# A wait of the load queue until six of eight state products are done, and sums of weight sizes put elsewhere on ScalarE

## The chip, the cores and the metric

One Trainium2 chip, all 8 of its cores. Each core computes one of the 8 sequences of the batch; the weights are the same for all, and no data passes between cores. The metric is the device time of the slowest core, in microseconds (us).

## What is computed

For each sequence the reference builds 192 rows of length 512 from a state space kernel, sets 128 text rows behind them (320 rows of 512), and runs one transformer block over them:

```
K = 2 * real(sum_n C[h,n] * exp(dtA[h,n] * l)),  l = 0..511        # h = 192 heads, n = 64 states
h = concat(K, txt)                                                 # 320 x 512
h = h + Attention(layernorm(h))       # 32 query heads, 8 key heads, 16 wide; Wq, Wk, Wv, Wo, bo
h = h + FFN(layernorm(h))             # down(silu(gate(x)) * up(x)), 2048 wide
qlinear(x, w):  ws = mean(|w|) + 1e-5;      wq = clip(round(w / ws), -1, 1)
                xs = max(|x|)/127 + 1e-5;   xq = clip(round(x / xs), -128, 127)
                y = (xq @ wq.T) * xs * ws
```

What matters here: each of the three FFN weights (gate, up, down; 4 MB each) must be read whole for its mean of absolute values before any of it can be rounded.

## The kernel before

Each engine has its own written order of instructions; semaphores join them. There is no planner.

**Loads.** SyncE (SP, `def _(sp)`) issues every DMA in one order: parameters, constants, four pieces of w_gate with the text behind the first, wk, wq, wv, four pieces of w_up (line 344), wo and bo (345, 346), the `spreads` matrices (349, once the state tables are built), four pieces of w_down (`load_down`, 357, each into a slot of w_gate's raw pieces once that piece is rounded: `s_w1[0]`, `s_gp`), and then the *stacks* (`stack`, 363): copies of the split queries that the later score matmuls read, and the *shifts* (`shifts`, 370) of each key head. What stands behind a wait of SP waits too.

**State products.** The 192 rows come in 8 chunks. VectorE makes two factors for each chunk (line 293, a ring of four buffers: chunk k needs the products of chunk k-4 done), GpSimd makes the time factors (1058) and, for chunks 3 to 6, the sum of the two factors (1064). TensorE multiplies them in matmuls of 128x32 by 128x16 (428): 48 for chunks 0 to 2 and 7, 24 for the others, each in two passes, with one weight load each; `s_k` counts the chunks. The products are copied to SBUF (304), turned by 16 transposes (438) and copied into rows by ScalarE (854 to 856) and VectorE. Then TensorE projects the text rows (445), and after the layer norm and its transposes (462, 466) the state rows.

**Weight sizes.** ScalarE sums absolute values: `abs_sum` (810) a whole piece of w_gate or w_up at once, `down_abs_sum` (819) a quarter of a piece of w_down. `totals` (1231) on VectorE adds the parts, `total` (402) on TensorE adds over the partitions, `scales` (1235, 1237) gives the scale and its inverse. w_gate is rounded by ScalarE (829, one piece) and GpSimd (1069), w_up by GpSimd (1085), w_down by GpSimd (1090); VectorE clips all twelve pieces behind the score loop (1247), four ahead of `normalise(2)`, eight ahead of `normalise(3)`.

**Attention.** Keys and queries are split into three bf16 parts (`part1`, `rest1`, `part2`, `part3`: lines 869, 1299, 873, 1303) and spread by head (`spread`, 492; `copy_spread`, 877). The loop over `r` runs 40 units: `rows` (514) gives scores for the row maxima (1317), every 5 units (a group, one key head) the maxima are turned (533) and become shifts (1324, 1326); ten units later (n = r - 10) `scores` (548, 552), exponentials on ScalarE (929), the weighted values (570, 573), their copies (910), `normalise` (1338, 1340) and the turned outputs (594). The total and scale of w_down stand in that loop at the group `SCALE_DOWN - 1`, and its last parts in ScalarE's units.

Of the kernel before, what the change touches and what calls it, by code (L numbers as in the profile page):

```python
# [65 lines left out]
SCALE_DOWN = 5  # L66
# [3 lines left out]
ABS_EARLY = (4, 6)  # L70
# [52 lines left out]
def program(nc, I, out):  # L123
    ctx = ExitStack()
    with ctx:
# [204 lines left out]
        with nc.Block() as block:  # L330
            @block.sync
            def _(sp):
# [10 lines left out]
                for r in range(PIECES):  # L343
                    sp.dma_start(raw_slot[4 + r], I["w_up"][r]).then_inc(s_raw[4 + r], 16)
                sp.dma_start(wo, I["wo"]).then_inc(s_wo, 16)
                sp.dma_start(bias[:], I["bo"]).then_inc(s_bo, 16)
                sp.wait_ge(s_a2, 1)
                sp.wait_ge(s_bd, 2)
# [23 lines left out]
                for r in DOWN_ORDER:  # L372
                    load_down(r)
                for part in range(3):
                    stack(2, part)
# [19 lines left out]
            def _(pe):  # L395
# [61 lines left out]
                pe.wait_ge(s_ws, 1)  # L457
                total(1, 2, bank[6])
# [9 lines left out]
                project(3, TEXT)  # L468
                pe.wait_ge(s_xT, 3)
# [294 lines left out]
            def _(act):  # L764
# [39 lines left out]
                def abs_sum(m, r, junk):  # L804

                    slot = 4 * m + r
                    act.wait_ge(s_raw[slot], 16)
                    if m == 1 and r:
                        act.wait_ge(s_abs, (1, PIECES + 1, PIECES + 2)[r - 1])
                    A(junk, raw_slot[slot], ACT.Abs, accum_out=acc[:, m, r:r + 1]).then_inc(s_abs, 1)  # L810
# [14 lines left out]
                def round_weights(m, r):  # L825

                    act.wait_ge(s_ws, m + 1)
                    act.wait_ge(s_abs, 2 * PIECES)
                    A(q_piece[m][r].bitcast(I16), raw_slot[4 * (m % 2) + r], ACT.Copy, scale=inv[:, m:m + 1]).then_inc(s_w1[m], 1)
# [14 lines left out]
                abs_sum(1, 3, q_piece[0][0])  # L844
# [15 lines left out]
                down_abs_sums((0, ABS_EARLY[0]))  # L860
# [23 lines left out]
                down_abs_sums(ABS_EARLY)  # L884
# [8 lines left out]
                for i in (3, 4, 5):  # L893
                    copy_spread(i)
                part1(3)
                copy_spread(6)
                part2(3)
                for i in (7, 8, 9, 10):
                    copy_spread(i)
                part1(4)  # L900
                copy_spread(11)
                part2(4)
# [14 lines left out]
                for n in range(ALL + 3):  # L917
                    if n < ALL:
                        g, u = divmod(n, GU)
                        p = g // 2  # L920
                        if n == UNITS:

                            act.wait_ge(s_up, PIECES)
                        if n % UNITS == 0 and p >= 2:
                            act.wait_ge(s_av, 2 * (p - 1))
                        for h in range(2):
                            act.wait_ge(s_sc, 2 * n + h + 1)
                            dst = pr[p % 2][:, 2 * (g % 2) + u // 2, 2 * (u % 2) + h, :] if u < 4 else pr[p % 2][:, 4, 2 * (g % 2) + h, :]
                            A(dst, bank[h][:, 0:SEQ], ACT.Exp).then_inc(s_e, 1)  # L929
                    if n in (0, 1):  # L930
                        copy_spread(14 + n)
                    if n == VALUES_AT + 3 - LAG:
                        copy_values()
                    if 2 <= n < 2 + ABS_PARTS * PIECES - ABS_EARLY[1]:
                        down_abs_sum(ABS_EARLY[1] + n - 2)
                    for todo in after.get(n, ()):
                        copy_outputs(*todo)
# [193 lines left out]
            def _(dve):  # L1131
# [136 lines left out]
                totals(1)  # L1268
# [23 lines left out]

                scales(1, 2, bank[6])
# [296 lines left out]
```

## Time and profile before

Runs of the kernel: 192.66, 193.51, 194.68 us (median 193.51). The profiled execution took 193.55 us.

| | |
|---|---|
| time of the profiled execution | 193.55 us |
| span of its slowest core (6) | 191.7 us; the eight cores 188.2 to 191.7 |
| busy: TensorE, VectorE, ScalarE, GpSimd | 72%, 67%, 65%, 30% |
| chain of waits, by engine | TensorE 58%, ScalarE 18%, issue 10%, VectorE 6%, GpSimd 4%, DMA 2% |
| sum over a piece of w_gate or w_up (810), a quarter piece of w_down (819) | 1.9 us, 0.63 us |
| GpSimd idle ahead of line 1085 | 24.9 us |
| sizes of loads, KB each | w_gate, w_up, w_down 4 x 1024; wq, wo 1024; spreads 1152; wk, wv, txt, bo 256; parameters 384 and 288; constants 67; one copy of a stack 80 (six to a stack) |

How to read it: times are from the span's start. An engine's share is an average over stages with different limits; the chain of waits, followed back from the last instruction, tells which engine set the end in which stage. "issue" in a chain or behind an idle time means that the engine waited for nothing that the profile shows.

### The profile page before, as it was taken

The page shows a single profiled execution, that of the slowest core. Times are in us where ns is not written, and L with a number is a line of the kernel's source. Part 1 is how long each engine was busy: PE and PEld are TensorE (multiplying, and loading weights), DVE is VectorE, ACT ScalarE, POOL GpSimd, SP SyncE. Part 2 cuts the span into 40 slices and gives each one's busy share as a digit, 9 for nine tenths or more (in the row PEclk, how much of TensorE's full clock was granted, in tenths as well). Part 3 has the DMA queues.
Part 4 walks back from the last instruction along what each step waited for, and adds up shares of the span by engine and source line. Part 5 has one row for each costly group of instructions (what it writes and reads, how often), then busy time and mean ns, then how long its engine had stood idle before and what let it go on. Part 6 is the DMA issues. An engine that isn't in the chain of part 4 may idle for free.

```text
span 191.7 us, 3671 instructions; the slowest of 8 cores (188.2 to 191.7 us)
## 1 busy us (share of the span) xinstructions
PE 138.8 (72%) x1418; PEld 80.8 (42%) x1418; DVE 129.1 (67%) x269; ACT 125.4 (65%) x251; POOL 58.5 (30%) x68
## 2 busy tenths in 40 slices
PE   0004002723869989969999899899998999899970
PEld 0003002723759967636633533434334444345540
DVE  1999999974335156964566977965674848887730
ACT  3999999992656554476899657666455147688500
POOL 2002099995561800000780097000000422211000
PEclk9999999999999999996999999999999999999997
DMA  6999999994079923034000100000000000000020
GB/s 173 238 316 304 323 368 309 332 318 140 7 238 268 313 77 86 4 86 120 1 6 2 28 3 5 0 1 5 0 0 0 0 3 0 0 0 3 0 109 27
DMA packets 6594, 20.19 MB, mean 105 GB/s; under 512 B 1010, under 2 KB 3570, under 8 KB 4658
## 3 DMA queue, kind: packets, MB, share of 16 engines
q1 hardware_dynamic: 6578, 19.97, 34.1%
q8 instruction: 11, 0.18, 0.5%
q14 instruction: 5, 0.04, 0.1%
HBM read 17.67 MB, written 0.66 MB: 96 GB/s over the span
## 4 chain that ended last, share of the span: by engine, by line
PE 58%; ACT 18%; issue 10%; DVE 6%; POOL 4%; DMA 2%; POOLq 0%; DVEq 0%; ACTq 0%
PE banks L428 6%; PE banks L600 6%; PE banks L445 6%; PE banks L514 6%; PE banks L548 5%; PE banks L570 5%; PE banks L694 3%; PE banks L715 3%; ACT work L781 3%; PE banks L492 3%; PE banks L573 2%; PE banks L552 2%; PE banks L698 2%; POOL work L1052 2%; DMA quantised_weights<-params 2%
## 5 line engine op out<-in xcount | busy, mean ns | idle before, releaser
L1317 DVE TENSOR_REDUCE maxima<-banks 128x2 f32<-128x640 f32 x40 | 32.7, 819 | 11.7 <-PE banks L514 11.3
L929 ACT ACTIVATE raw_weights<-banks 128x320 f32<-128x320 f32 x40 | 15.9, 441 | 9.3 <-PE banks L548 6.1
L929 ACT ACTIVATE work<-banks 128x320 f32<-128x320 f32 x40 | 16.8, 438 | 6.9 <-PE banks L548 4.7
L548 PE MATMUL banks<-work 98*128 98x320 bf16 x64 | 18.9, 311 | 2.2 <-ACT work L929 1.4
L428 PE MATMUL banks<-work 128*32 128x16 f32 x576 | 11.5, 215 | 10.2 <-issue 8.6
L514 PE MATMUL banks<-work 96*128 96x320 bf16 x80 | 18.1, 309 | 0.6 <-ACT work L877 0.5
L293 DVE TENSOR_TENSOR work<-work,banks 128x768 f32<-128x768 f32 x16 | 14.2, 943 | 4.1 <-PE banks L428 4.1
L428 PEld LDWEIGHTS banks<-work 128*32 128x32 f32 x576 | 11.0, 156 | 11.0 <-issue 8.9
L1085 POOL TENSOR_SCALAR quantised_weights<-raw_weights,inverse_weight_scales 128x2048 int16<-128x2048 f32 x4 | 7.8, 1973 | 24.9 <-DMA work<-quantised_weights 24.9
L810 ACT ACTIVATE quantised_weights<-raw_weights 128x2048 bf16<-128x2048 f32 x8 | 15.2, 1916 | 0.0
L694 PE MATMUL banks<-quantised_weights,raw_weights 128*128 128x512 bf16 x64 | 14.6, 379 | 0.6 <-DVE work L1435 0.5
L445 PE MATMUL banks<-quantised_weights,attention_weights 128*128 128x128 f32 (+2 forms) x72 | 14.8, 365 | 0.0
L407 PE MATMUL banks<-constants 128*128 128x128 f32 x8 | 2.0, 438 | 16.2 <-DVE moments L1181 16.2
L548 PEld LDWEIGHTS banks<-work 98*128 98x128 bf16 x64 | 6.1, 98 | 16.3 <-ACT work L929 6.2
L445 PEld LDWEIGHTS banks<-quantised_weights,attention_weights 128*128 128x128 f32 x72 | 12.6, 238 | 0.1
L600 PE MATMUL banks<-attention_weights,raw_weights 128*128 128x512 f32 x24 | 12.0, 609 | 0.0
L1095 POOL TENSOR_SCALAR row_scalars<-row_scalars 128x1 f32<-128x1 f32 x3 | 0.7, 226 | 36.8 <-DVE row_scalars L1388 36.8
L1090 POOL TENSOR_SCALAR quantised_weights<-raw_weights,inverse_weight_scales 128x2048 int16<-128x2048 f32 x4 | 7.8, 1972 | 10.6 <-DVE inverse_weight_scales L1237 10.6
L819 ACT ACTIVATE quantised_weights<-raw_weights 128x512 bf16<-128x512 f32 x16 | 10.0, 628 | 0.6 <-DMA raw_weights<-w_down 0.6
L945 ACT ACTIVATE raw_weights<-banks,row_scalars 128x512 f32<-128x512 f32 x10 | 6.8, 682 | 5.5 <-PE banks L694 4.7
L415 PE MATMUL banks<-constants,work 128*128 128x128 f32 x4 | 1.1, 431 | 12.3 <-DVE work L1251 12.3
L1435 DVE SCALAR_TENSOR_TENSOR work<-banks,row_scalars,raw_weights 128x512 f32<-128x512 f32 x10 | 7.5, 746 | 3.6 <-ACT raw_weights L945 3.3
(236 smaller groups left out, 320.2 us busy)
## 6 DMA issues: line engine op xcount, KB each, us to landing
raw_weights<-w_gate SPq DMA_DIRECT2D x4, 1024.0 KB, 13.2
raw_weights<-w_up SPq DMA_DIRECT2D x4, 1024.0 KB, 25.7
raw_weights<-w_down SPq DMA_DIRECT2D x4, 1024.0 KB, 10.4
quantised_weights<-spreads SPq DMA_DIRECT2D x1, 1152.0 KB, 15.9
attention_weights<-wq SPq DMA_DIRECT2D x1, 1024.0 KB, 19.2
attention_weights<-wo SPq DMA_DIRECT2D x1, 1024.0 KB, 31.5
work<-work SPq DMA_DIRECT2D x12, 80.0 KB, 2.9
out<-raw_weights SPq DMA_DIRECT2D x2, 256.0 KB
```

Of the source, the lines that this page charges most:

```text
L293: return tt(SF[k % RING][u].rearrange("p g (j a q) -> p (g j) a q", j=HJ, a=NP), (cosq, sinq)[u][:, c, :].unsqueeze(2).to_broadcast(shape) ...
L428: ins = mm(kernel_bank(k)[NA * j:NA * j + NA, i, :], SF[k % RING][u][:, i, NA * j:NA * j + NA], T[:, HJ * (CH * k + i) + j, :], start=(u = ...
L445: ins = mm(bank[PROJ[n]][:, tokens], w, xT[:, c, tokens], start=(c == 0), stop=(c == FC - 1))
L514: ins = mm(bank[R0 + 2 * (r % 2) + k][:, 0:SEQ], qsf[p][0:KR, 128 * t:128 * t + 128], ks[0:KR, 2 * p + t // 10, :], start=True, stop=True)
L548: ins = mm(o, ks[0:KR + 2, g, 128 * (u // 2):128 * (u // 2) + 128], qs[g // 2][0:KR + 2, GRP * (g % 2) + 2 * (u % 2) + h, :], start=True, ...
L570: ins = mm(o, vt[:, ch, g, :], pr[p % 2][:, 2 * gp + ch, j, :], start=(ch == 0), stop=False)
L600: return mm(bank[OUTB[t]], a, wo[:, pair, :], start=(pair == 0), stop=(pair == PAIRS - 1))
L694: ins = mm(bank[b[n % 2]], xqT[t % 2][:, c, :], w[:, c, 512 * n:512 * n + 512], start=(c == 0), stop=(c == FC - 1))
L810: A(junk, raw_slot[slot], ACT.Abs, accum_out=acc[:, m, r:r + 1]).then_inc(s_abs, 1)
L819: A(q_piece[2][3][:, cut], raw_slot[piece][:, cut], ACT.Abs, accum_out=acc[:, 2, k:k + 1]).then_inc(s_abs, 1)
L929: A(dst, bank[h][:, 0:SEQ], ACT.Exp).then_inc(s_e, 1)
L1317: v.reduce_max(mx[:, 2 * r:2 * r + 2], ps[:, k:k + 2, 0:SEQ], axis=AX.X).then_inc(s_mr, 1)
```

## The change

SP waits for the sixth chunk ahead of the last piece of w_up; wo and bo go behind w_down. The wait for the state tables ahead of `spreads` goes, as the new one implies it. On ScalarE the last sum over w_up moves behind the copied rows and writes its unread output to another place; the six w_down parts ahead of the splits go, five stand between the copies of the spread heads, and eleven at the units of `ABS_AT`. `totals(1)` and `total(1, 2)` move behind the normalised rows and `project(3, TEXT)`. The scale of w_down moves from group 4 to group 7 of the loop. No amount of work changes.

```diff
-SCALE_DOWN = 5
+SCALE_DOWN = 8
-ABS_EARLY = (4, 6)
+ABS_EARLY = 5
+ABS_AT = (2, 3, 4, 6, 8, 10, 16, 18, 20, 26, 28)
+UP_AHEAD = 3
@@ sync
                 for r in range(PIECES):
+                    if r == UP_AHEAD:
+                        sp.wait_ge(s_k, CHUNKS - 2)
                     sp.dma_start(raw_slot[4 + r], I["w_up"][r]).then_inc(s_raw[4 + r], 16)
-                sp.dma_start(wo, I["wo"]).then_inc(s_wo, 16)
-                sp.dma_start(bias[:], I["bo"]).then_inc(s_bo, 16)
-                sp.wait_ge(s_a2, 1)
-                sp.wait_ge(s_bd, 2)
                 sp.dma_start(spreads, I["spreads"]).then_inc(s_sel, 16)
...
                 for r in DOWN_ORDER:
                     load_down(r)
+                sp.dma_start(wo, I["wo"]).then_inc(s_wo, 16)
+                sp.dma_start(bias[:], I["bo"]).then_inc(s_bo, 16)
                 for part in range(3):
                     stack(2, part)
@@ tensor
                 project(2, TEXT)
-                pe.wait_ge(s_ws, 1)
-                total(1, 2, bank[6])
...
                 project(3, TEXT)
+                pe.wait_ge(s_ws, 1)
+                total(1, 2, bank[6])
                 pe.wait_ge(s_xT, 3)
@@ scalar
-                        act.wait_ge(s_abs, (1, PIECES + 1, PIECES + 2)[r - 1])
+                        act.wait_ge(s_abs, (1, PIECES + 1, PIECES + 3)[r - 1])
...
-                    act.wait_ge(s_abs, 2 * PIECES)
+                    act.wait_ge(s_abs, PIECES + 2)
...
                 copy_kernel(nc.scalar.copy, 0, 4).then_inc(s_kc, 1)
-                abs_sum(1, 3, q_piece[0][0])
                 act.wait_ge(s_k, CHUNKS - 1)
...
                 rows_out(0, 2)
                 rows_out(2, 1)
-                down_abs_sums((0, ABS_EARLY[0]))
+                abs_sum(1, 3, q_piece[2][3])
...
-                down_abs_sums(ABS_EARLY)
                 part1(0)
...
                 for i in (3, 4, 5):
                     copy_spread(i)
+                down_abs_sum(0)
                 part1(3)
                 copy_spread(6)
                 part2(3)
-                for i in (7, 8, 9, 10):
+                for i in (7, 8):
                     copy_spread(i)
+                down_abs_sum(1)
+                copy_spread(9)
+                down_abs_sum(2)
+                copy_spread(10)
+                down_abs_sum(3)
                 part1(4)
                 copy_spread(11)
+                down_abs_sum(4)
                 part2(4)
...
-                    if 2 <= n < 2 + ABS_PARTS * PIECES - ABS_EARLY[1]:
-                        down_abs_sum(ABS_EARLY[1] + n - 2)
+                    if n in ABS_AT:
+                        down_abs_sum(ABS_EARLY + ABS_AT.index(n))
@@ vector
                 copy_kernel(v.tensor_copy, CHUNKS - 1, 1).then_inc(s_kd, 1)
-                totals(1)
...
                 ts(xb[0:64, 1, :], H0[0:64, 1, :], mv[0:64, 2, 0:1], rs[0:64, 2:3], ALU.subtract, ALU.mult).then_inc(s_xb, 1)
+                totals(1)
                 scales(1, 2, bank[6])
```

## Rows read from the trace of the kernel before

**Rows 1.** Spans of the cores and the clock granted to TensorE.
```profile
core 0: 189.0 us, clock 0.986
...
core 6: 191.7 us, clock 0.985
core 7: 190.1 us, clock 0.979
```

**Rows 2.** TensorE's timeline, core 6: start, length, instructions, idle time before.
```profile
33.25 3.93 PE L428 MATMUL banks<-work 128*32 128x16 f32 x206 [1.65 <-POOL work L1058]
41.83 2.48 PE L428 MATMUL banks<-work 128*32 128x16 f32 x128 [4.65 <-issue]
47.38 1.17 PE L428 MATMUL banks<-work 128*32 128x16 f32 x50 [3.07 <-issue]
...
51.44 2.32 PE L428 MATMUL banks<-work 128*32 128x16 f32 x118 [0.87 <-issue]
54.25 1.62 PE L438 MATMUL banks<-constants,quantised_weights 96*64 96x96 f32 x9 [0.48 <-DVE quantised_weights L304]
56.95 1.33 PE L438 MATMUL banks<-constants,quantised_weights 96*64 96x96 f32 x7 [1.08 <-issue]
58.07 5.29 PE L445 MATMUL banks<-quantised_weights,attention_weights 128*128 128x128 f32 x24
```

**Rows 3.** DMA of core 6, of 37.19 to 41.83, then 48 to 51.44.
```profile
DMA packets 279, 1.46 MB, mean 314 GB/s; under 512 B 35, under 2 KB 35, under 8 KB 127
...
q8 instruction: 1, 0.02, 1.8%
...
DMA packets 1, 0.02 MB, mean 5 GB/s; under 512 B 0, under 2 KB 0, under 8 KB 0
```

**Rows 4.** TensorE's timeline of core 5 around its third gap.
```profile
46.22 1.17 PE L428 MATMUL banks<-work 128*32 128x16 f32 x50 [3.34 <-issue]
...
49.74 2.33 PE L428 MATMUL banks<-work 128*32 128x16 f32 x118 [0.32 <-issue]
```

**Rows 5.** Stretches, core 6: busy time by engine, granted clock, DMA share, GB/s.
```profile
0.00:34.80 34.80, 4.71 (x100) 4.07 (x103) 29.97 (x73) 31.51 (x47) 13.34 (x18) 1.00 0.95 291
...
57.00:63.30 6.30, 6.30 (x33) 6.30 (x34) 3.19 (x10) 3.34 (x11) 1.40 (x3) 1.00 0.99 272
```

**Rows 6.** Timelines of VectorE and of GpSimd, core 6, around the last factors.
```profile
38.28 3.53 DVE L293 TENSOR_TENSOR work<-work,banks 128x768 f32<-128x768 f32 x4
...
45.52 1.80 POOL L1064 TENSOR_TENSOR work<-work 128x768 f32<-128x768 f32 x1 [1.70 <-DVE work L293]
```

**Rows 7.** TensorE's timeline of core 0, the text projections.
```profile
56.12 3.48 PE L445 MATMUL banks<-quantised_weights,attention_weights 128*128 128x128 f32 x24
```

**Rows 8.** TensorE's timeline of core 6, first rows that read a stack.
```profile
83.81 0.43 PE L514 MATMUL banks<-work 96*128 96x320 bf16 x2
```

**Rows 9.** ScalarE's timeline, core 6, at two of its idle times.
```profile
66.79 0.44 ACT L869 ACTIVATE work<-banks 128x320 bf16<-128x320 f32 x1 [0.69 <-PE banks L445]
...
78.51 0.42 ACT L877 CAST work<-banks 96x320 bf16<-96x320 f32 x1 [0.63 <-PE banks L492]
```

**Rows 10.** VectorE's timeline, core 6, where it makes the shifts of a group.
```profile
103.45 0.28 DVE L1324 TENSOR_SCALAR attention_weights<-banks 10x128 bf16<-10x128 f32 x1 [0.34 <-PE banks L533]
...
110.46 0.26 DVE L1324 TENSOR_SCALAR attention_weights<-banks 10x128 bf16<-10x128 f32 x1
...
117.16 0.28 DVE L1324 TENSOR_SCALAR attention_weights<-banks 10x128 bf16<-10x128 f32 x1 [0.34 <-PE banks L533]
...
131.36 0.28 DVE L1324 TENSOR_SCALAR attention_weights<-banks 10x128 bf16<-10x128 f32 x1 [2.46 <-PE banks L533]
```

**Rows 11.** Timelines of GpSimd and VectorE, core 6, the weights' rounding and clips.
```profile
110.64 7.81 POOL L1090 TENSOR_SCALAR quantised_weights<-raw_weights,inverse_weight_scales 128x2048 int16<-128x2048 f32 x4 [10.62 <-DVE inverse_weight_scales L1237]
...
137.85 4.90 DVE L1247 TENSOR_SCALAR quantised_weights<-quantised_weights 128x2048 bf16<-128x2048 int16 x8
145.38 0.21 DVE L1338 RECIPROCAL inverse_sums<-banks 128x8 f32<-128x8 f32 x1 [2.63 <-PE banks L585]
```

## The prediction, made before the changed kernel was timed

> **What bounds the kernel now.** I read the spans first: core 6 is the slowest with 191.7 us, core 0 takes 189.0 [rows 1]. The profiled execution took 193.55 us, 1.85 us more than that span, and stands at the median of the runs (193.51), so the sums below are made on the span and 1.85 us is added. The chain of waits puts 10% of the span on "issue", so I read TensorE's own timeline next, around the state products (line 428) [rows 2]. The reader is to see three gaps inside one loop of small matmuls, 4.65, 3.07 and 0.87 us, then 1.08 us inside the transposes of line 438, each with "issue" as its end: no tensor was late. Between the first two gaps stand 128 matmuls in 2.48 us, and as many weight loads go with them: some 256 instructions. The DMA view of those gaps gives the cause [rows 3]: in the first gap one packet of 0.02 MB of an instruction queue moves among 278 data packets at 314 GB/s; ahead of the third it moves alone. TensorE runs out of instructions, and a block of them comes by DMA through the engines that load the weights. The distance from one restart to the next is one round trip of such a block: 41.83 to 47.38 = 5.55 us with loads in flight, 47.38 to 51.44 = 4.06 us without [rows 2], and 46.22 to 49.74 = 3.52 us on core 5 [rows 4]. Calling the distance a trip is an inference: it supposes that a block is asked for when the one before it starts to run.
>
> The Trainium skill, "Runtime: NRT & Kernel Launch", section "Instruction fetch mechanics", says that instructions arrive in blocks of 256 (16 KiB) over a DMA queue of the sequencer's own, which fits these rows; it also says that the cost of crossing a block is mostly hidden. By that second rule the gaps are not fetches and a pause of the loads earns nothing (193.5 us, the third rival); the gap of 4.65 us speaks against it.
>
> **The pause of the loads.** SP now sends three pieces of w_up, waits until six of the eight chunks are done, and then sends the last piece and everything behind it. What goes ahead of the pause is 9,699 KB by the DMA issue sizes, 9.93 MB; at the 291 GB/s of the first 34.8 us [rows 5] it is in by 34.1 to 34.8 us. Today data still flow at 314 GB/s through the first gap [rows 3].
>
> Step by step on the slowest core. The first block that was late was asked for 128 matmuls before the gap. At 3.93 us for 206 matmuls that is 2.44 us, so at 37.19 - 2.44 = 34.75 us, just as the loads would now end. The quiet trip is bounded by the two rows: 3.5 and 4.06 us. With 4.06, restarts fall at 38.8, 42.9 and 46.9; with 3.52 at 38.3, 41.8 and 45.3. The last run of 2.33 us [rows 2] then ends at 49.3 or at 47.6, where it ends at 53.8 now.
>
> A second limit is the data. VectorE makes factors 4 and 5 until 41.81 in two pairs of 1.8 us, the pair of chunk 6 could follow at once, to 43.6, and GpSimd's sum (1.80 us) takes it to about 45.6 [rows 6]. So chunk 6 cannot start before 45.6 and the products cannot end before about 48.2. The products end 4.5 to 5.6 us earlier. I take 4.8, nearer the slow trip, because the slowest core had that one.
>
> **What gives some back.** The block behind the last run is asked for at about 46.6, and by then w_up's last piece and the spreads flow (sent at about 44.5, when chunk 5 is done). That trip is a loaded one, 5.5 us (51.44 to 56.95 [rows 2]), while TensorE reaches the boundary 4.4 us after its restart (51.44 to 55.87). So every core gets a gap of about 1.1 us there. Behind it the 24 text projections may also run slow: 5.29 us on core 6 after its gap, 3.48 us on core 0 without one [rows 2, 7]. Core 6 already pays both, so its own sum gets nothing added (bounds -1.1, no gap at all, and +1.1, one twice as long). A core like core 0 gets 1.1 to 2.9 us less than its shift, but starts 2.7 us below core 6, so it ends level with core 6 at most.
>
> **The queue behind the pause.** Behind SP's wait stand w_up's last piece, spreads (1,152 KB), w_down, now wo and bo, and the stacks. Together that is 7,552 KB (7.73 MB), then 480 KB for the first stack. At the 272 GB/s of a loaded stretch [rows 5] 8.2 MB from 46 us are in at 76. The stack's reader is line 514 at 83.81, 79.0 after the shift [rows 8]: covered by 3 us, and if that cover goes each microsecond of lateness is one lost. w_up's last piece lands near 50 (46 and 1.05 MB at 291 GB/s); its sum on ScalarE now runs behind the copies of the transposed rows, which end today with line 438 at 58.3, then near 53.5: covered by 3 us. bo lands near 75; GpSimd's three bias adds wait for it with nothing behind them but the rounding at line 1085, ahead of which it idles 24.9 us by the page. SP's issues are the same in number.
>
> **Sums over w_up and w_down on ScalarE.** The last w_up sum (1.9 us) moves to the place of four w_down parts of 0.63 us (2.5 us together), which it doesn't fill: 0. The two parts that stood ahead of the splits of the keys were followed by 0.69 us of idle time until the projection was there (line 869 at 66.79 [rows 9]): 0, bounds 0 and -0.3. The total of w_up (two small matmuls and a reduction of VectorE) only changes its place. Five parts of 0.62 us go between stack copies, where gaps are about as long: 0.63 us ahead of line 877 at 78.51 [rows 9]. I take +0.1, bounds 0 and +0.6 (each gap missed by 0.1). Eleven parts instead of ten go among the units, spread to unit 28. Five units take 7.01 us with the last parts and the total of w_down in them, and 6.70 without [rows 10], so a crowded block costs 0.3. One is relieved and one is loaded: 0, bounds -0.5 and +0.5.
>
> **The down scale at group 8.** Total, scale and reciprocal move from unit step 26 to 41, where VectorE idles 2.46 us [rows 10]: 0, bounds -0.3 (the relief at 26) and +0.3. GpSimd's rounding of w_down, 7.81 us, then starts at about 131.7 instead of 110.64 and ends at 139.5 on today's clock. VectorE's clips of it are the last four of the twelve, from 140.3, and behind the clips it idles 2.63 us until 145.38 [rows 11]. No row shows a VectorE clip beside GpSimd's rounding. Bounds: nothing, or each of eight clips of 0.61 us holds GpSimd up for its length, 4.9 us, end 144.4, last clip at 145.0, still in time for 145.38. I take 0 and keep +0.5.
>
> **Sum.** 191.7 - 4.8 + 0.1 = 187.0 us span; with 1.85 us the time is 188.85. I forecast **188.8 us**, 2.4% below the median. Its own range is 187.5 to 190.3, from the two trips and the bounds above.
>
> **Rivals.**
> *Everything is relieved.* The fourth block also comes within 4.4 us, as on core 0, and the projections stay near 3.5 us. Then core 6 gains 5.4 + 1.1 + 1.8 and core 7 (190.1 us), whose only share is 5.4, ends last at 184.7: 186.5 us. Against it: the moved loads are in flight just then. Chance 0.14.
>
> *The pause comes too late.* The tail of the third piece still holds up the first block (a loaded trip, here 5.8 us, to 40.5), and the next two are quiet: 44.3, 48.1, end 50.4. That gives 3.4 instead of 4.8: 190.2 us. For it: the two times, 34.75 and 34.8, coincide. Chance 0.17.
>
> *The gaps are not a matter of the loads*, so the change does not do what it says. The trips stay, what moves is hidden: 193.5 us. Against it are the two lengths of trip. Chance 0.08.
>
> *The queue behind the pause is late.* Stacks and first shifts stand in order behind 7.7 MB. They are in time down to 8.2 MB in 33 us, 250 GB/s, and the whole gain is gone when they come 4.7 us late, at 218 GB/s. At 200 GB/s they land at 87, eight microseconds late: 196.8 us. For it: 272 GB/s is not far above 250. Against it: the first 34.8 us ran at 291. Chance 0.05, most of it slower.
>
> The forecast keeps 0.56. The range that holds the time 8 times in 10 takes in the full relief and the late pause: 186.5 to 191.3. A measurement of this kernel cannot tell less than about 1% (1.9 us) from no change. Faster by more than 1%: 0.56 + 0.14 + 0.13 of the late pause = 0.83. Within 1%: 0.08 + 0.04 = 0.12. Slower: 0.05.
>
> **What the changed profile would show.** Step one: DMA idle between 35 and 46 us, restarts of line 428 at about 38.8, 42.9 and 46.9, the first copy of line 304 on VectorE near 49. Step two: a gap of 1 us inside line 438 on most cores. Step three: no idle time that ends in a stack's DMA ahead of line 514. Step four: gaps of ScalarE between stack copies filled, with no more of it in the chain of waits there. Step five: GpSimd at line 1090 until about 135, and VectorE still waiting for TensorE ahead of line 1338. The prediction is wrong if the first gap stays at 4.6 us with DMA idle, or if a new wait for DMA or for GpSimd stands in the chain.

## Result: slower, by one per cent

The changed kernel takes 196.79 us (median of 15 runs, 193.72 to 197.72). Run beside it, the kernel before has a median of 194.68 us (15 runs), which includes some runs disturbed by something outside the kernel; the ratio, taken without them, is 1.010, 95% interval 1.006 to 1.014, so about 1.9 us slower. The forecast was 188.8 us and faster. The profiled execution of the changed kernel took 196.18 us.

The spans of its cores and the clock granted to TensorE, which answer to [rows 1] (core 6 is the slowest, core 7 the fastest):

```profile
core 0: 193.5 us, clock 0.972
...
core 2: 190.6 us, clock 0.998
...
core 6: 194.4 us, clock 0.967
core 7: 189.1 us, clock 0.979
```

Core 6 is the slowest in both profiles, and its events, in us, make the ledger:

| event on core 6 | before | after | after - before |
|---|---|---|---|
| first transpose of the products (438, now 441) | 54.25 | 48.86 | -5.4 |
| last moments of the state rows (VectorE) | 60.49 | 58.91 | -1.6 |
| shift of group 1 | 79.38 | 77.42 | -2.0 |
| shift of group 8 | 131.36 | 129.35 | -2.0 |
| first row normalised for the FFN (1396, now 1404) | 148.91 | 151.51 | +2.6 |
| span | 191.7 | 194.4 | +2.7 |

The products gain 5.4 us. Between the first transpose and the last moments 3.8 us go back, and between group 8 and the first normalised row another 4.6. The same two stretches stand out on all cores (means of eight, us): products -4.7, transposes to moments +3.0 (5.4 to 8.5), group 8 to first normalised row +3.2 (17.5 to 20.7). All else together is +1.2, of which 0.8 lie between the first spread copy and group 3. There the granted clock falls to half near 85 us, for 3.4 or 6.8 us, on five cores of the kernel before and on seven of the changed one. Without a fall this stretch takes 25.2 to 25.5 us, with one of 3.4 us about 26.7, with one of 6.8 us 27.7 to 28.0. Whether the change makes these falls more frequent is not shown.

**First stretch: TensorE's fourth block of instructions.** TensorE's timeline of the changed kernel, core 6 (start, length, instructions, idle time before and what ended it), answers to [rows 2]:

```profile
37.61 1.68 PE L431 MATMUL banks<-work 128*32 128x16 f32 x82 [0.55 <-issue]
40.27 1.36 PE L431 MATMUL banks<-work 128*32 128x16 f32 x48 [0.98 <-POOL work L1072]
...
45.62 2.76 PE L431 MATMUL banks<-work 128*32 128x16 f32 x144 [0.72 <-POOL work L1072]
48.86 1.62 PE L441 MATMUL banks<-constants,quantised_weights 96*64 96x96 f32 x9 [0.48 <-DVE quantised_weights L306]
55.36 1.33 PE L441 MATMUL banks<-constants,quantised_weights 96*64 96x96 f32 x7 [4.88 <-issue]
56.48 3.91 PE L448 MATMUL banks<-quantised_weights,attention_weights 128*128 128x128 f32 x24
```

The three gaps of 4.65, 3.07 and 0.87 us are one of 0.55; from there on the products wait for GpSimd's sums of factors (line 1072). But inside the transposes, where 1.08 us stood, there are 4.88 us that end in "issue". The other cores have 1.60 to 4.62 us there. SP's issues on the same core:

```profile
44.94 0.33 SPq L349 DMA_DIRECT2D raw_weights<-w_up  x1
45.31 0.43 SPq L350 DMA_DIRECT2D quantised_weights<-spreads  x1
47.58 4.23 SPq L358 DMA_DIRECT2D raw_weights<-w_down  x4
```

The DMA view of core 6 from 46.1 to 52.9, then from 52.9 to 55.4:

```profile
DMA packets 181, 1.39 MB, mean 204 GB/s; under 512 B 16, under 2 KB 16, under 8 KB 16
...
q1 hardware_dynamic: 181, 1.39, 77.3%
...
q1 hardware_dynamic: 80, 0.72, 99.2%
q8 instruction: 1, 0.02, 2.8%
```

In the first 6.8 us no packet of the instruction queue moves, only data of the resumed loads. The block's packet starts at 52.91 and TensorE restarts 2.45 us later. The blocks before it have their packets at 35.24, 38.65 and 43.11. Counted from the restart at 37.61, the next block began 128 matmuls on, near 41.3 (46 matmuls into the row at 40.27, where cores 0, 1, 2 and 4 have a short gap of their own). The one after it began near 46.1, 26 matmuls into the row at 45.62 (where a kernel of experiment 3 is late with it, its row breaks off at 26). So the packets of 38.65 and 43.11 came 1.0 and 1.8 us behind the start of the block before, and the one of 52.91 came 6.8 behind it: some 5 us late. The first data of the resumed loads move at 47.15, and 1.4 MB of them go ahead of the packet. On all eight cores it is so: 1.3 to 1.6 MB of data go first, and the packet comes 3.7 to 6.8 us behind the request. That a block is asked for when the one before it starts is still the prediction's inference; these counts fit it.

**Second stretch: clips on VectorE beside roundings on GpSimd.** Timelines of VectorE and GpSimd on core 6, changed kernel, answering to [rows 10, 11]:

```profile
129.64 0.28 DVE L1334 SCALAR_TENSOR_TENSOR attention_weights<-banks,attention_weights 10x128 bf16<-10x128 f32 x1
129.85 5.69 DVE L1255 TENSOR_SCALAR quantised_weights<-quantised_weights 128x2048 bf16<-128x2048 int16 x4
135.47 0.19 DVE L1346 RECIPROCAL inverse_sums<-banks 128x8 f32<-128x8 f32 x1
...
137.61 6.39 DVE L1255 TENSOR_SCALAR quantised_weights<-quantised_weights 128x2048 bf16<-128x2048 int16 x8
...
129.53 9.72 POOL L1098 TENSOR_SCALAR quantised_weights<-raw_weights,inverse_weight_scales 128x2048 int16<-128x2048 f32 x4 [32.03 <-DVE inverse_weight_scales L1245]
```

The first four clips took 2.48 us in the kernel before:

```profile
131.88 2.48 DVE L1247 TENSOR_SCALAR quantised_weights<-quantised_weights 128x2048 bf16<-128x2048 int16 x4
```

Now they take 5.69, and `normalise(2)` behind them starts late. They do not wait for data: these four are w_gate's pieces, rounded before the last load of w_down could be issued at 51.48, while GpSimd now rounds w_down. GpSimd's four roundings, 7.81 us before, take 9.72. The groups of instructions of two short windows (129.8 to 130.0, then 134.5 to 134.7; busy us, mean ns of one) show single instructions of the two engines side by side:

```profile
L1255 DVE TENSOR_SCALAR quantised_weights<-quantised_weights 128x2048 bf16<-128x2048 int16 x1 | 2.2, 2198 | 0.0
L1098 POOL TENSOR_SCALAR quantised_weights<-raw_weights,inverse_weight_scales 128x2048 int16<-128x2048 f32 x1 | 2.0, 1974 | 32.0 <-DVE inverse_weight_scales L1245 32.0
...
L1098 POOL TENSOR_SCALAR quantised_weights<-raw_weights,inverse_weight_scales 128x2048 int16<-128x2048 f32 x1 | 2.9, 2917 | 0.0
L1255 DVE TENSOR_SCALAR quantised_weights<-quantised_weights 128x2048 bf16<-128x2048 int16 x1 | 2.4, 2380 | 0.0
```

A clip of 0.6 us that starts 0.3 us after a rounding takes 2198 ns: the rounding, not lengthened, runs to 131.50, and the clip ends 0.55 us behind it. A rounding that meets clips is lengthened to 2917 ns. The chain of waits of core 6 goes through exactly this:

```profile
129.64 0.28 DVE attention_weights L1334
129.92 5.62 DVE quantised_weights L1255 x4
135.54 0.13 DVE inverse_sums L1346
...
137.75 1.30 PE banks L573 x8
```

The Trainium skill, "SBUF — State Buffer", section "Who interferes with whom", has the rule: VectorE in a two-port mode and GpSimd share a pair of ports, and "Whoever issues first gets the shared pair for the whole instruction; the other fully blocks". The trace agrees: 2198 ns is close to the rest of a 1974 ns rounding (1.65 us) plus one clip (0.61).

What the late `normalise(2)` costs is seen on TensorE, core 6 and then core 2:

```profile
136.04 0.33 PE L597 MATMUL banks<-constants,attention_weights 128*128 128x128 f32 x1 [1.32 <-DVE attention_weights L1348]
...
137.75 1.30 PE L573 MATMUL banks<-raw_weights,work 128*32 128x320 f32 x8 [0.28 <-DVE raw_weights L1358]
```

```profile
135.12 0.33 PE L597 MATMUL banks<-constants,attention_weights 128*128 128x128 f32 x1 [1.31 <-DVE attention_weights L1348]
...
136.82 0.74 PE L573 MATMUL banks<-raw_weights,work 128*32 128x320 f32 x8 [0.37 <-DVE raw_weights L1358]
```

Both wait 1.3 us. On core 2 eight matmuls then take 0.74 us as before, and the stretch from group 8 to the first normalised row takes 19.3 us, 1.8 more than the 17.5 before. On core 6 the same eight take 1.30 us: from 137.2 the granted clock is half for 6.8 us, and the stretch takes 22.2. The stretches of these windows on core 6 (busy time by engine, granted clock before the DMA share):

```profile
37.61:45.62 8.01, 5.63 (x228) 5.20 (x228) 7.77 (x12) 6.70 (x9) 7.51 (x6) 1.00 0.02 4
...
128.00:136.70 8.70, 7.09 (x39) 2.98 (x37) 7.48 (x13) 4.20 (x11) 7.17 (x3) 1.00 0.01 2
136.70:146.00 9.30, 9.02 (x58) 2.50 (x62) 6.97 (x11) 3.38 (x9) 2.55 (x2) 0.63 0.00 0
```

The first of them also shows the pause: DMA share 0.02. The last shows the clock, 0.63 as a mean, 2.4 GHz falling to 1.2 for most of it. Six of the eight cores have such a fall in this stretch, of 3.4 or 6.8 us; cores 1 and 2 have none, and 19.3 us both. So the clips cost 1.8 us alone and up to 4.6 with the clock.

### The profile page after: what moved, and what is told of

Same layout as the page of the kernel before. It is cut to its first block, busy times and chain, and to the rows that moved or that the text cites. A ratio compares the mean times of both kernels' runs of the same rounds, so it can differ in the third digit from the quotient of the medians.

```text
span 194.4 us, 3670 instructions; the slowest of 8 cores (189.1 to 194.4 us)
## 1 busy us (share of the span) xinstructions
PE 141.2 (73%) x1418; PEld 80.2 (41%) x1418; DVE 133.9 (69%) x269; ACT 125.3 (64%) x251; POOL 60.7 (31%) x68
## 4 chain that ended last, share of the span: by engine, by line
PE 48%; DVE 28%; issue 8%; ACT 7%; POOL 5%; DMA 2%; DVEq 0%; POOLq 0%; ACTq 0%
PE banks L573 6%; PE banks L517 5%; PE banks L551 5%; PE banks L603 5%; DVE work L295 4%; POOL work L1072 3%; DVE quantised_weights L1255 3%; PE banks L697 3%; PE banks L718 3%; PE banks L576 3%; PE banks L448 3%; PE banks L479 2%; PE banks L701 2%; PE banks L555 2%; DMA quantised_weights<-params 2%
## 5 line engine op out<-in xcount | busy, mean ns | idle before, releaser
L551 PE MATMUL banks<-work 98*128 98x320 bf16 x64 | 19.4, 322 | 2.0 <-ACT work L937 1.4
L1098 POOL TENSOR_SCALAR quantised_weights<-raw_weights,inverse_weight_scales 128x2048 int16<-128x2048 f32 x4 | 9.7, 2446 | 32.0 <-DVE inverse_weight_scales L1245 32.0
L448 PE MATMUL banks<-quantised_weights,attention_weights 128*128 128x128 f32 (+2 forms) x72 | 13.6, 338 | 0.0
L603 PE MATMUL banks<-attention_weights,raw_weights 128*128 128x512 f32 x24 | 13.0, 650 | 0.0
L1255 DVE TENSOR_SCALAR quantised_weights<-quantised_weights 128x2048 bf16<-128x2048 int16 x12 | 12.1, 1071 | 0.0
L448 PEld LDWEIGHTS banks<-quantised_weights,attention_weights 128*128 128x128 f32 x72 | 11.3, 212 | 0.1
L1093 POOL TENSOR_SCALAR quantised_weights<-raw_weights,inverse_weight_scales 128x2048 int16<-128x2048 f32 x4 | 7.8, 1976 | 11.3 <-DMA work<-quantised_weights 11.3
## 6 DMA issues: line engine op xcount, KB each, us to landing
attention_weights<-wq SPq DMA_DIRECT2D x1, 1024.0 KB, 18.8
```

Source lines behind the costliest of these rows:

```text
L448: ins = mm(bank[PROJ[n]][:, tokens], w, xT[:, c, tokens], start=(c == 0), stop=(c == FC - 1))
L551: ins = mm(o, ks[0:KR + 2, g, 128 * (u // 2):128 * (u // 2) + 128], qs[g // 2][0:KR + 2, GRP * (g % 2) + 2 * (u % 2) + h, :], start=True, ...
L603: return mm(bank[OUTB[t]], a, wo[:, pair, :], start=(pair == 0), stop=(pair == PAIRS - 1))
L1255: ts(q_piece[m][r], q_piece[m][r].bitcast(I16), -1.0, 1.0, ALU.max, ALU.min).then_inc(s_w2, 1)
```

## Experiments

Theory A: the down scale at group 8 puts clips beside roundings, and the late `normalise(2)` costs the larger part. Theory B: the loads that resume at 45 us hold up the fourth block and cost the rest. Rivals: the moved sums on ScalarE, or the queue behind the pause, make the loss. The means below are over the eight cores of each profile; "products" is the start of the first transpose.

**1. The scale alone, on the kernel before; the changed kernel without it; and with the first four clips elsewhere.** With the scale back at group 5 its sums must be done by then, so eleven of them stand at units 2 to 12 in a_scale5 and in all that are built on it.

```diff
# b_scale8, against before
-SCALE_DOWN = 5
+SCALE_DOWN = 8
# a_scale5, against after
-SCALE_DOWN = 8
+SCALE_DOWN = 5
-ABS_AT = (2, 3, 4, 6, 8, 10, 16, 18, 20, 26, 28)
+ABS_AT = (2, 3, 4, 5, 6, 7, 8, 9, 10, 11, 12)
# a_tail0, against after: all twelve clips behind normalise(2)
-TAIL_CLIPS = 4
+TAIL_CLIPS = 0
```

b_scale8: 

> The kernel before with SCALE_DOWN = 8 alone. Theory A (VectorE's first four clips run beside GpSimd's rounding of w_down and each waits for a whole rounding, and where TensorE idles for it the granted clock falls): the four clips take about 5.7 us instead of 2.48, GpSimd's four roundings 9.7 instead of 7.8, the stretch from the last shift (131.4 before) to the first centred row (148.9) grows from 17.5 us to 19.3 where the clock stays and to 20.7-22.2 where it falls; time 195.5 to 198. Rival (the loss of the changed kernel comes from ScalarE's sums at late units or from the front): clips 0.62 us each, stretch 17.5 to 17.8, time 193.5 to 193.9.

a_scale5: 

> The changed kernel with SCALE_DOWN = 5 again and the eleven sums over w_down at units 2 to 12, so that w_down is rounded in the middle of the loop; pause and front as changed. Theory A: the products still end near 49, the last shift stands near 129.4 on the slowest core (131.4 before), the stretch behind it is 17.5 us again, time 191.3 to 192. Rival (the sums between the stack copies and among the units take the gain): time 193 or more, with the last shift near 131.

a_tail0: 

> The changed kernel with TAIL_CLIPS = 0: all twelve clips stand behind normalise(2), none ahead of it. Theory A: VectorE reaches normalise(2) at once, TensorE doesn't wait there and the clock does not fall near 137; GpSimd's four roundings take 7.9 us and end near 137.5, twelve clips of 0.62 us take 7.5 us behind 135, the stretch from the last shift to the first centred row is 17.5 to 18.5 us; time 191.3 to 192.5. Rival (w_down's rounding is simply late and the clips wait for its data): stretch still above 19 us, time above 194.

Measured against before (192.58 us beside these runs): b_scale8 1.016 (1.013 to 1.020), a_scale5 1.0035 (1.0005 to 1.0066), a_tail0 1.010 (1.006 to 1.014). The scale alone makes the kernel before 3.1 us slower, as theory A had it; the other two are slower than their expectations under it (193.17 us for a_scale5, 194.62 for a_tail0). VectorE and GpSimd of b_scale8's slowest core (4):

```profile
131.62 5.69 DVE L1247 TENSOR_SCALAR quantised_weights<-quantised_weights 128x2048 bf16<-128x2048 int16 x4
...
131.29 9.72 POOL L1090 TENSOR_SCALAR quantised_weights<-raw_weights,inverse_weight_scales 128x2048 int16<-128x2048 f32 x4 [33.55 <-DVE inverse_weight_scales L1237]
```

The two durations are the changed kernel's, to the hundredth. The stretch behind group 8 takes 19.3 us on six cores, and 20.7 and 22.2 on the two whose clock falls there. In a_scale5 the stretch from group 8 is back at 17.5 us on every core. In a_tail0 no clip stands beside the first roundings, GpSimd is at its old 7.81 us, and the wait has moved, as core 3 shows (VectorE, then GpSimd):

```profile
133.95 0.21 DVE L1346 RECIPROCAL inverse_sums<-banks 128x8 f32<-128x8 f32 x1 [1.82 <-PE banks L588]
...
137.77 8.94 DVE L1255 TENSOR_SCALAR quantised_weights<-quantised_weights 128x2048 bf16<-128x2048 int16 x12
146.63 0.20 DVE L1346 RECIPROCAL inverse_sums<-banks 128x8 f32<-128x8 f32 x1
...
131.74 7.81 POOL L1098 TENSOR_SCALAR quantised_weights<-raw_weights,inverse_weight_scales 128x2048 int16<-128x2048 f32 x4 [33.36 <-DVE inverse_weight_scales L1245]
```

`normalise(2)` is in time (VectorE idles 1.82 us ahead of it), but twelve clips take 8.94 us where 4.90 and 2.63 of idle stood [rows 11], so `normalise(3)` is late; the stretch is 18.8 us on the mean. Theory A holds, and moving the clips is no cure. What is left without the scale, a_scale5, is still not faster than before. Its fourth gap, 1.6 to 4.1 us, is theory B's part, and its eleven sums in a row have a share of 0.6 us (experiment 6).

**2. The pause taken out.** wo and bo stay behind w_down, the sums stay where the change put them, the scale is at group 5.

```diff
# a5_nopause, against a_scale5
-                    if r == UP_AHEAD:
-                        sp.wait_ge(s_k, CHUNKS - 2)
...
+                sp.wait_ge(s_a2, 1)
+                sp.wait_ge(s_bd, 2)
                 sp.dma_start(spreads, I["spreads"]).then_inc(s_sel, 16)
```

> a_scale5 without the pause: SP sends all four pieces of w_up and the spreads at once, wo and bo stay behind w_down. Theory B (blocks of instructions wait behind the loads' packets): gaps of some 4 and 3 us inside the state products return, the products end near 53, time 193 to 194.5. Rival (the products gain from wo, bo and the sum over w_up being out of the way, not from the pause): with 2.3 MB less in flight after 42 us the second gap is gone, products end near 50.5, time 191.5 to 192.5.

Measured beside a_scale5: 0.998 (0.994 to 1.002). The interval only just overlaps a_scale5's, and the profiles agree in sign: mean span 187.5 us against 188.4. Products come at 51.3 instead of 49.1 us, transposes to moments take 5.0 instead of 8.3. So the pause as placed takes 2.2 us off the products and puts 3.4 into the transposes. Of the two expectations the rival's came out: the first gap is back (3.57 to 4.38 us), but the second, 3.07 us on core 6 of the kernel before, is 1.36 there with wo and bo out of the way. Experiment 5 takes that up. SP and TensorE, core 6 of a5_nopause:

```profile
49.15 4.22 SPq L357 DMA_DIRECT2D raw_weights<-w_down  x4
...
48.14 2.33 PE L430 MATMUL banks<-work 128*32 128x16 f32 x118 [0.32 <-issue]
50.94 2.74 PE L440 MATMUL banks<-constants,quantised_weights 96*64 96x96 f32 x16 [0.48 <-DVE quantised_weights L306]
```

Here too megabytes of w_down are issued about when the fourth block is asked for, but at 49.15, behind the restart at 48.14 instead of ahead of it; the block's packet moves at 49.34, and there is no fourth gap on any core. What is in the queues first matters, but half a microsecond behind the restart is not always enough. The profiles of before, a5_nopause, b_wobo and a5_nopause5 have 32 cores. On 16 of them w_down is issued 1.0 us behind the restart, and none has a fourth gap. On the other 16 it is issued 0.4 to 0.75 us behind, and seven have one, of 0.3 to 1.6 us (cores 3, 4 and 6 of before: 0.53, 1.63 and 1.08).

**3. When the loads resume.** If theory B holds, holding the burst back until the transposes are done takes the fourth gap away.

```diff
# f_two, against a_scale5: w_up's last piece after chunk 4, the rest behind the transposes
-                        sp.wait_ge(s_k, CHUNKS - 2)
+                        sp.wait_ge(s_k, 4)
                     sp.dma_start(raw_slot[4 + r], I["w_up"][r]).then_inc(s_raw[4 + r], 16)
+                sp.wait_ge(s_tr, 3)
...
-                sp.dma_start(wo, I["wo"]).then_inc(s_wo, 16)
-                sp.dma_start(bias[:], I["bo"]).then_inc(s_bo, 16)
                 for part in range(3):
                     stack(2, part)
                 shifts(0)
+                sp.dma_start(wo, I["wo"]).then_inc(s_wo, 16)
+                sp.dma_start(bias[:], I["bo"]).then_inc(s_bo, 16)
# f_k6tr3, against f_two: w_up's last piece after chunk 6
-                        sp.wait_ge(s_k, 4)
+                        sp.wait_ge(s_k, CHUNKS - 2)
```

f_two: 

> a_scale5 with the pause ended in two steps: w_up's last piece goes when chunk 4 of the products is done (near 40.5 us), the spreads and all behind them when three quarters of the transposes are done (near 51), and wo and bo go behind the first stack and shifts. Theory B (a block of instructions stands behind the data packets in flight when it is asked for): the fourth block, asked for near 46, finds the queues empty and is there before the ninth transpose; no gap inside the transposes, their copies' last moments (bn_aggr) near 54 on all cores instead of 55.5 to 58.6; 2 to 3 us less than a_scale5, time 189 to 191. Rival (what is gained ahead is lost to later blocks or late weights): a new gap behind 55 us or a wait for a load; time above 192.

f_k6tr3: 

> As f_two, but w_up's last piece waits for six chunks as in the changed kernel; everything behind it waits for the transposes. Theory B, the amount in flight decides: only 1 MB stands ahead of the fourth block, it starts when that has nearly passed (near 50) and restarts TensorE near 52: a gap of 1 to 2 us on every core, and no core with 3 to 5; time 190 to 191.5. Rival (it is the moment of the first packets, not the amount): gaps of 2 to 5 us as in a_scale5, time near 193.

Measured against before (192.26): f_two 1.0135 (1.007 to 1.020), f_k6tr3 1.011 (1.007 to 1.015), both slower, where less than before was expected. For theory B they are clear all the same. In f_two the fourth gap is gone on every core, and the piece of w_up that was sent at 42.02 on core 7 holds up the third block in its place (gaps of 0.6 to 3.0 us). TensorE, core 7 of f_two:

```profile
49.64 2.32 PE L432 MATMUL banks<-work 128*32 128x16 f32 x118 [2.75 <-issue]
52.45 2.74 PE L442 MATMUL banks<-constants,quantised_weights 96*64 96x96 f32 x16 [0.48 <-DVE quantised_weights L306]
...
93.29 0.45 PE L552 MATMUL banks<-work 98*128 98x320 bf16 x1 [3.83 <-DMA work<-attention_weights]
```

In f_k6tr3, with one piece ahead of the fourth block instead of the whole burst, its gap is 1.0 to 2.7 us where a_scale5 has 1.6 to 4.1. Ahead of the block's packet 0.94 to 1.05 MB of data move there, just the piece of 1.05 MB, where the changed kernel has 1.3 to 1.6 MB. The gap follows the loads wherever they are put. The times are worse for another reason, seen in the last row: wo and bo, now between the stacks, hold up the shift of head 1, and TensorE waits for that DMA (3.83 us on core 7 of f_two, up to 2.8 in f_k6tr3), on core 7 with half the clock for 6.8 us behind it. Six cores of f_two have no such wait, and its mean span is 188.7 us against 189.4 before, but the slowest core sets the time.

**4. Both repairs at once.** Loads resume behind the transposes, w_down's last piece, bo and wo are spread over the stacks, w_up's sum comes behind the transposed copies, its total and scale later still.

```diff
# v1, against a_scale5 (SP's part)
-                        sp.wait_ge(s_k, CHUNKS - 2)
+                        sp.wait_ge(s_tr, 3)
...
-                for r in DOWN_ORDER:
+                for r in DOWN_ORDER[:3]:
                     load_down(r)
-                sp.dma_start(wo, I["wo"]).then_inc(s_wo, 16)
                 sp.dma_start(bias[:], I["bo"]).then_inc(s_bo, 16)
...
                 shifts(0)
+                load_down(DOWN_ORDER[3])
...
                     shifts(g)
+                    if g == 1:
+                        sp.dma_start(wo, I["wo"]).then_inc(s_wo, 16)
```

> A version by theory B: as a_scale5, but the pause ends only when three quarters of the transposes are done; the order behind it is w_up's last piece, spreads, three pieces of w_down, bo, the first stack and shifts, the last piece of w_down, the other stacks, the shifts of head 1, wo; the last sum over w_up stands behind the copies of the transposed rows and its total behind the state projections. Theory B: products end near 49, no gap inside the transposes, last moments near 54 on all cores (55.9 to 57.0 without a pause, 55.4 to 58.6 with that of the changed kernel); no wait for a shift's or a stack's DMA; time 188.5 to 190.5, ratio 0.98 to 0.99. Rival (a later load always costs more than the gap): a wait of ScalarE for w_up's last piece or of TensorE for a DMA, time 192 or more.

Measured: 1.001 (0.995 to 1.007). The first part works as well as it can: products at 48.8, and 5.0 us to the moments on every core, with no fourth gap, so 53.8 where the kernel before has 59.2. Of those 5.4 us, 1.2 go on the way to the spread copies (10.2 against 9.0), which was not taken apart, and 3.0 more by group 8, with this wait on core 2:

```profile
91.96 0.45 PE L553 MATMUL banks<-work 98*128 98x320 bf16 x1 [2.73 <-DMA work<-attention_weights]
```

The slowest core keeps nothing; the mean span keeps 1.2 us. The expected 188.5 to 190.5 us was missed.

**5. The one part that is left: wo and bo behind w_down.**

```diff
# b_wobo, against before
-                sp.dma_start(wo, I["wo"]).then_inc(s_wo, 16)
-                sp.dma_start(bias[:], I["bo"]).then_inc(s_bo, 16)
                 sp.wait_ge(s_a2, 1)
...
                     load_down(r)
+                sp.dma_start(wo, I["wo"]).then_inc(s_wo, 16)
+                sp.dma_start(bias[:], I["bo"]).then_inc(s_bo, 16)
```

> The kernel before with wo and bo behind w_down, and nothing else. If the gain of a5_nopause comes from 1.3 MB less in flight: second gap near 1.2 us instead of 3.1, products end near 51.3, time 190.8 to 192 (ratio 0.985 to 0.997). If it needs the sums moved as well, the time is that of before or above, by ScalarE waiting for w_down ahead of the splits.

Measured, beside f_two: 0.992 (0.988 to 0.996), 190.91 us, as expected. This is faster than both kernels. TensorE, core 6 of b_wobo:

```profile
40.84 2.48 PE L428 MATMUL banks<-work 128*32 128x16 f32 x128 [3.85 <-issue]
44.47 1.17 PE L428 MATMUL banks<-work 128*32 128x16 f32 x50 [1.15 <-issue]
...
48.52 2.32 PE L428 MATMUL banks<-work 128*32 128x16 f32 x118 [0.87 <-issue]
51.33 2.74 PE L438 MATMUL banks<-constants,quantised_weights 96*64 96x96 f32 x16 [0.48 <-DVE quantised_weights L304]
```

The second gap of [rows 2], 3.07 us, is 1.15. With 1,280 KB less behind w_up, little is in flight when the second block is asked for: 8 GB/s from 40.84 to 43.00, where the kernel before has 327 in its stretch from 41.8 to 44.4. No burst comes ahead of the fourth.

**6. Repeats, and what the sums cost.** The changed kernel, b_wobo and a5_nopause again, side by side.

after2: 

> The changed kernel again, beside the runs of this call: ratio 1.006 to 1.014 as first measured.

b_wobo5: 

> The kernel before with wo and bo behind w_down, again with more rounds beside a5_nopause5: ratio 0.988 to 0.996 if the first measurement holds.

a5_nopause5: 

> a5_nopause again. It differs from b_wobo5 by the places of the sums alone (five between stack copies, none ahead of the splits, w_up's last one behind the copied rows). If these moves cost nothing, as forecast, both ratios agree within 0.003; if the difference of the first measurements (0.9978 against 0.9921) is real, the moves cost 0.5 to 1 us, and the distance from the first spread copy to the second shift (17.2 us in the kernel before) is longer by as much.

Measured: after2 1.018 (1.009 to 1.026), b_wobo5 0.989 (0.980 to 0.997), a5_nopause5 0.994 (0.988 to 0.999). a5_nopause5 and b_wobo5 differ only in where the sums and totals stand: 191.67 against 190.58 us; in their first runs, which did not stand side by side, 191.78 against 190.91. From group 3 to group 8 the first takes 35.5 us on every core, the second 34.9, both times. So eleven sums in a row at units 2 to 12 cost 0.6 us for certain, about 1 by the medians. That is the experiments' placing, not the changed kernel's: with the sums spread to unit 28 it takes 35.1 us there, and so does b_scale8, which has the sums of before. In the changed kernel the sums therefore cost nothing in that stretch, and the 0.2 us are the scale's.

Put together, by ratios: wo and bo late -0.8 to -1.2%, the pause about +0.6% (a_scale5 against a5_nopause, whose intervals overlap), the scale at group 8 +1.6%. Their sum, +1.0 to +1.4%, fits the two measurements of the changed kernel, 1.010 and 1.018.

## Why the prediction was wrong, step by step

On core 6 a span of 187.0 us was forecast, and 194.4 came: 7.4 us more. The gap inside the transposes makes 3.8 of them and the scale at group 8 another 4.6, less 0.6 that the products gained beyond the forecast and 0.4 elsewhere.

- **The pause of the loads** came out nearly as worked. The last packet of the loads ahead of the pause starts at 34.56. The first restart is at 37.61 on core 6, ahead of the 38.3 to 38.8 of the two trips, and the products end 5.4 us earlier there (4.7 on the mean) where 4.8 was taken. The second limit of the working, GpSimd's sums of factors, sets the end: the rows at 40.27 to 45.62 wait for it, and the products end at 48.38, where that limit gave 48.2. The rival "the pause comes too late" fell. The rival that the gaps are not a matter of the loads fell too. The Trainium skill, "Runtime: NRT & Kernel Launch", section "Instruction fetch mechanics", calls the cost of crossing a block mostly hidden; the trace does not agree where loads are in flight (4.65 us before, 4.88 after), and comes near it with DMA idle (0.55).
- **"What gives some back"** is the first step that failed. Its mechanism was right and was put in the right place, even the time of the request (46.6; about 46.1 by the count above). The term was mis-sized: a loaded trip of 5.5 us from [rows 2], and so a gap of 1.1 us, with "core 6 gets nothing added"; measured are 9.3 us from 46.1 to 55.36 and gaps of 1.6 to 4.9 us. The 5.5 us was read where the loads came behind the request: on core 6 before, the restart is at 51.44, w_down is issued at 51.91, and the block's packet starts at 52.61 and takes 3.5 us to move. Here six loads of 1,024 or 1,152 KB were issued from 44.94 to 51.8, the first two of them ahead of the request; the packet took 1.1 us, but started 6.8 us behind the request. The bounds of that step, 1.1 us either side, were too tight for a condition that no row showed. Its smaller guess, slow projections on core 6, also missed, in the good direction: 3.91 us instead of 5.29.
- **The queue behind the pause** was covered, as forecast: no row of line 517 waits for a DMA, and GpSimd waits for bo 12 to 15 us without harm, as taken. The experiments with wo later show how thin the cover of the shifts is.
- **The sums on ScalarE** were taken at +0.1. The changed kernel has +0.2 us from the moments to the spread copies (9.2 against 9.0). a5_nopause has these sums without the pause and stands at 9.0, so the later loads are the likelier cause. From group 3 to group 8 the sums cost nothing (experiment 6). The bound of 0.5 for a crowded block of units was of the right size: eleven in a row cost 0.6.
- **The down scale at group 8**, "I take 0 and keep +0.5", is the second step that failed and the larger one: +1.8 us without and up to +4.6 with the fall of the clock. It had seen that clips would stand beside roundings, and bounded GpSimd's hold-up by VectorE (measured 1.9 us, inside 0 to 4.9). It left out the other direction, VectorE held up by GpSimd, and it looked only at the eight clips behind `normalise(2)`. The four ahead of it are w_gate's and have nothing to do with w_down's data, but they start 0.3 us behind its first rounding. They took 3.2 us more, and they, unlike GpSimd, have a reader at once. What TensorE's wait for that reader does to the clock was in no term either.
- No rival had two small losses that come together. The side of "slower" was held by the queue alone. That the late queue's price, 196.8 us, is the measured median is chance: no stack was late and TensorE never waited for a DMA behind the pause.

## What to carry to other kernels

An engine that issues hundreds of small instructions depends on its own instruction stream, so look at what is ahead of the next block's packet, not only at how long a block takes: loads issued a microsecond before the request left TensorE idle for 1.6 to 4.9 us, loads issued a microsecond after it for none, and half a microsecond after it for up to 1.6. When an instruction moves to a time when another engine's instructions run beside it, price both as the one that is held, and ask which of them has a reader waiting. And measure each part of a change alone: here the only part worth keeping was the one that was there for another part's sake.

## What the runs showed of the hardware

- A short wait of TensorE can cost more through the clock than by itself: waits of 1.3 us on two cores, one with no fall, one followed by 6.8 us at half clock, stretches of 19.3 and 22.2 us. Six of eight cores fall in the changed kernel, two of eight in b_scale8 with the same clips; no row here shows why these.
- That half clock costs small matmuls nothing. In the profile before, core 2 has a granted clock of 0.50 from 41 to 51 us and core 0 has 1.00; 128 matmuls of line 428 take 2.48 us on both. Matmuls of 128x320 slow down, from 0.74 to 1.30 us for eight. The stretch 41 to 51 us of the kernel before, core 2, then core 0 (columns as above):

```profile
41.00:51.00 10.00, 6.03 (x275) 5.76 (x277) 4.43 (x7) 5.19 (x7) 5.75 (x4) 0.50 0.46 155
...
41.00:51.00 10.00, 5.88 (x266) 5.61 (x268) 5.13 (x8) 5.89 (x7) 6.56 (x4) 1.00 0.44 148
```

- Instruction packets: on core 6 each start of TensorE behind a gap is 2.4 us (37.61, 55.36) behind the packet's start (35.24, 52.91), and on the eight cores 2.2 to 2.9 us behind the fourth block's. With DMA idle the packets of core 6 move 1.0 and 1.8 us after the block before begins, which makes a quiet trip of 3.4 to 4.2 us.
- Data that start to move about when the block is asked for go first: 1.05 MB at most in f_k6tr3, which sends one piece, 1.3 to 1.6 MB in the changed kernel. Still open: why some packets start 2.3 to 3.3 us behind the request with hardly any data ahead of them (0.12 MB at most; cores 3 and 4 of before, cores 0 and 4 of b_wobo); and why the fourth gap differs so much (1.6 to 4.9 us) between cores with the same program. The cost of v1 ahead of its spread copies was not taken apart.
